# Routed slots with standing up weights, fetched for each slot from HBM

## The edit

The up products of a slot are turned around: the weights stand (128 x 128 blocks) and the 128 tokens of the slot move, so that the result has the features on the partitions and is not turned again before the down product. The up weights of a slot are no longer taken from the nine experts in SBUF at an address that a register gives, but fetched from HBM for each slot, in two halves (w1 and w2, 512 KB each), into two sets of fixed places that slots take in turn (`w_in` and the two `zpad` tensors, which are free in this stage). Of experts 1 to 8 only the down weights are loaded into their old place. The fetches of slots 0 and 1 are issued before the slots' rows. Two of the semaphores are left out, and one is shared with an earlier stage.

```diff
--- before.py
+++ after.py
@@ -168,7 +168,7 @@
 
         OWN = 3592 + 1024
         spare = expert_w[:, :, :].rearrange("p e n -> p (e n)")
-        EXPERT = 2 * DC * FF + FC * D
+        EXPERT, DOWN = 2 * DC * FF + FC * D, 2 * DC * FF
         arena_b = spare[:, 5 * EXPERT:5 * EXPERT + UNITS * T]
 
         class Stream:
@@ -301,8 +301,13 @@
         slot_rows = A.unit(19).rearrange("p (q d) -> p q d", q=2)
         slot_t = A.unit(10).rearrange("p (q c n) -> p q c n", q=2, c=DC)
         slot_out = A.unit(8).rearrange("p (q d) -> p q d", q=2)
-        slot_h, slot_g = [A.unit(13), A.unit(14)], [A.unit(15), A.unit(16)]
+        slot_h, slot_g = [A.unit(13), A.unit(14)], [A.unit(11), A.unit(12)]
         slot_g_t = [A.chunk(11, 4, 1), A.chunk(12, 4, 1)]
+
+        flat_in = w["w_in"][:, :, :].rearrange("p c n -> p (c n)")
+        flat_pads = [z[:, :, :, :].rearrange("p a b n -> p (a b n)") for z in zpads]
+        slot_w = [[z.rearrange("p (c n) -> p c n", c=DC) for z in of]
+                  for of in ([flat_in[:, 0:DC * FF], flat_in[:, DC * FF:2 * DC * FF]], [z[:, 0:DC * FF] for z in flat_pads])]
 
         x1_dram = nc.dram_tensor("x1_scratch", (TILES, P, DC, T), F32).ap()
         pooled_dram = nc.dram_tensor("pooled_scratch", (TILES, P, DC, T), F32).ap()
@@ -431,12 +436,11 @@
         pe_slot_t = signal("pe_slot_t", 2, before=2)
         slot_t_ready = signal("slot_t_ready", 2)
         pe_slot_h = further(pe_up, TILES - 1, 2)
-        pe_slot_u = signal("pe_slot_u", 2)
+        slot_w_in = [[signal(f"slot_w_in_{p}{which}", 16) for which in (0, 1)] for p in (0, 1)]
+        pe_slot_u = further(val_ready, TILES, 2)
         slot_tanh = further(h_tanh, TILES - 1, 2)
         slot_h_ready = further(h_read, TILES - 1, 2)
         slot_g_ready = further(g_ready, TILES - 1, 2)
-        pe_slot_g_t = signal("pe_slot_g_t", 2)
-        slot_g_t_ready = signal("slot_g_t_ready", 2)
         pe_slot_out = further(pe_down, TILES - 1, 2)
         slot_out_ready = signal("slot_out_ready", 2, before=1)
         pe_up_late = further(pe_slot_h, SLOT_PAIRS, FC)
@@ -621,15 +625,39 @@
                     sp.wait_ge(last_scattered.sem, 2 * NS * 16)
                     sp.wait_ge(sort_dve.sem, ORDER_STEPS)
                     for e in range(5, EXPERTS):
-                        sp.dma_start(expert_w[:, e, :], dram["expert_w"][e]).then_inc(late_expert_in.sem, 16)
+                        sp.dma_start(expert_w[:, e, DOWN:], dram["expert_w"][e][:, DOWN:]).then_inc(late_expert_in.sem, 16)
+
+            def slot_rows_of(n, p):
+                sp.dma_start(slot_rows[:, p, :], slot_in_dram[bass.ds(n, 1)].rearrange("a p d -> (a p) d")) \
+                    .then_inc(slot_rows_in[p].sem, 16)
+
+            def slot_weights_of(expert, p, which):
+                at = which * DC * FF
+                sp.dma_start(slot_w[p][which].rearrange("p c n -> p (c n)"),
+                             dram["expert_w"][bass.ds(expert, 1)][:, :, at:at + DC * FF].rearrange("a p n -> (a p) n")) \
+                    .then_inc(slot_w_in[p][which].sem, 16)
+
+            for p in (0, 1):
+                expert = sp.value_load(slot_expert[0:1, p:p + 1])
+                for which in (0, 1):
+                    slot_weights_of(expert, p, which)
             sp.wait_ge(scattered[0].sem, scattered[0].at(2, 0))
             sp.wait_ge(scattered[1].sem, scattered[1].at(1, 0))
-            with sp.Fori(0, SLOT_PAIRS) as i:
+            for p in (0, 1):
+                slot_rows_of(p, p)
+            with sp.Fori(0, SLOT_PAIRS - 1) as i:
                 for p in (0, 1):
-
-                    sp.wait_ge(pe_slot_t.sem, pe_slot_t.at(i, p - 1))
-                    sp.dma_start(slot_rows[:, p, :], slot_in_dram[bass.ds(i * 2 + p, 1)].rearrange("a p d -> (a p) d")) \
-                        .then_inc(slot_rows_in[p].sem, 16)
+                    expert = sp.value_load(slot_expert[0:1, bass.ds(i * 2 + 2 + p, 1)])
+
+                    sp.wait_ge(pe_slot_t.sem, pe_slot_t.at(i, p + 1))
+                    slot_rows_of(i * 2 + 2 + p, p)
+
+                    sp.wait_ge(pe_slot_h.sem, pe_slot_h.at(i, p + 1))
+                    slot_weights_of(expert, p, 0)
+                    sp.wait_ge(pe_slot_u.sem, pe_slot_u.at(i, p + 1))
+                    slot_weights_of(expert, p, 1)
+            for which in (0, 1):
+                sp.wait_ge(slot_w_in[1][which].sem, slot_w_in[1][which].at(SLOT_PAIRS, 0))
             sp.wait_ge(x2_stored[0].sem, x2_stored[0].at(1, 0))
             sp.wait_ge(x2_stored[1].sem, x2_stored[1].at(2, 0))
 
@@ -693,8 +721,9 @@
             pool.wait_ge(setup_dve.sem, DVE_ALL)
             for u in (0, 1):
                 pool.wait_ge(pe_temporal.sem, pe_temporal.at(PAIRS - 1, 1, u))
-            for e in range(5):
-                pool.dma_start(expert_w[:, e, :], dram["expert_w"][e]).then_inc(expert_in.sem, 16)
+            pool.dma_start(expert_w[:, 0, :], dram["expert_w"][0]).then_inc(expert_in.sem, 16)
+            for e in range(1, 5):
+                pool.dma_start(expert_w[:, e, DOWN:], dram["expert_w"][e][:, DOWN:]).then_inc(expert_in.sem, 16)
             slot_in_rows = slot_in_dram.rearrange("n p d -> (n p) d")
             slot_out_rows = slot_out_dram.rearrange("n p d -> (n p) d")
             pool.wait_ge(slots_zeroed.sem, 16)
@@ -897,8 +926,6 @@
             def slot_out_of(i, k):
 
                 q = k % 2
-                act.wait_ge(pe_slot_g_t.sem, pe_slot_g_t.at(i, k + 1))
-                a(slot_g_t[q], psum[:, 4, :].rearrange("p (c n) -> p c n", c=FC), ACT.Copy).then_inc(slot_g_t_ready.sem, 1)
                 act.wait_ge(pe_slot_out.sem, pe_slot_out.at(i, k + 1))
 
                 act.wait_ge(slot_stored[q].sem, slot_stored[q].at(i, 0))
@@ -2024,25 +2051,20 @@
                 ins.then_inc(pe_slot_t.sem, 1)
 
             def slot_up(i, k, which, done):
-                expert = pe.value_load(slot_expert[0:1, bass.ds(i * 2 + k, 1)])
+                q = k % 2
+                pe.wait_ge(slot_w_in[q][which].sem, slot_w_in[q][which].at(i, 16 * (k // 2 + 1)))
                 if which == 0:
                     pe.wait_ge(slot_t_ready.sem, slot_t_ready.at(i, k + 1))
-                add_up(psum[:, 2 * which + k % 2, :],
-                       [(slot_t[:, k % 2, c, :], routed_weight(expert, (which * DC + c) * FF, FF)) for c in range(DC)]) \
-                    .then_inc(done.sem, 1)
-
-            def slot_turn_g(i, k):
-                pe.wait_ge(slot_g_ready.sem, slot_g_ready.at(i, k + 1))
                 for m in range(FC):
-                    ins = nc.tensor.transpose(psum[:, 4, m * P:(m + 1) * P], slot_g[k % 2][:, m * P:(m + 1) * P],
-                                              w["ident"][:, :])
-                ins.then_inc(pe_slot_g_t.sem, 1)
+                    ins = add_up(psum[:, 2 * which + q, m * P:(m + 1) * P],
+                                 [(slot_w[q][which][:, c, m * P:(m + 1) * P], slot_t[:, q, c, :]) for c in range(DC)])
+                ins.then_inc(done.sem, 1)
 
             def slot_down(i, k):
                 expert = pe.value_load(slot_expert[0:1, bass.ds(i * 2 + k, 1)])
 
                 pe.wait_ge(slot_out_ready.sem, slot_out_ready.at(i, k))
-                pe.wait_ge(slot_g_t_ready.sem, slot_g_t_ready.at(i, k + 1))
+                pe.wait_ge(slot_g_ready.sem, slot_g_ready.at(i, k + 1))
                 add_up(psum[:, 6, 0:D],
                        [(slot_g_t[k % 2][:, m, :], routed_weight(expert, 2 * DC * FF + m * D, D)) for m in range(FC)]) \
                     .then_inc(pe_slot_out.sem, 1)
@@ -2050,7 +2072,6 @@
             def slot_step(i, k):
 
                 slot_up(i, k, 0, pe_slot_h)
-                slot_turn_g(i, k - 1)
                 slot_up(i, k, 1, pe_slot_u)
                 slot_turn(i, k + 1)
                 slot_down(i, k - 1)
@@ -2265,7 +2286,6 @@
             with pe.Fori(0, SLOT_PAIRS - 1) as i:
                 for k in (1, 2):
                     slot_step(i, k)
-            slot_turn_g(SLOT_PAIRS - 1, 0)
             slot_down(SLOT_PAIRS - 1, 0)
             shared_up(3, range(FC))
             shared_down(3)
```

## The program it belongs to

```python
def swiglu(x, w1, w2, w3):
    h = x @ w1
    return h * jax.nn.sigmoid(h) * (x @ w2) @ w3
gate_out = x @ gate_w                                # 8 experts
top_v, top_i = jax.lax.top_k(gate_out, 2)
masked = jnp.full_like(gate_out, -1e+20)
masked = masked.at[bi, si, top_i].set(top_v)
probs = jax.nn.softmax(masked, axis=-1)
w = jnp.where(chosen, probs, 0.0)
out = jax.vmap(one_expert, in_axes=(0, 0, 0, 2))(ew1, ew2, ew3, w).sum(0)   # one_expert: swiglu * w
out = out + swiglu(x, sw1, sw2, sw3)                 # the shared expert
...
x = x + _L0_attn_ref(_L0_cond_ref(x, ...))
x = x + _L0_ffn_ref(_L0_cond2_ref(x, ...), gate_w, ew1, ew2, ew3, sw1, sw2, sw3)
x = x + _L1_attn_ref(_L1_cond_ref(x, ...), ...)
x = x + _L1_ffn_ref(_L1_cond2_ref(x, ...), weight, bias)
```

## Where the time went without the edit

| | |
|---|---|
| time, median of 3 runs | 1286.47 us (1285.67 to 1292.1) |
| profiled execution, its own time | 1290.51 us |
| profiled execution, span | 1288.6 us |
| PE busy | 1012.8 us (79%) |
| PEld busy | 603.3 us (47%) |
| DVE busy | 773.7 us (60%) |
| ACT busy | 499.0 us (39%) |
| POOL busy | 68.9 us (5%) |
| moved by DMA | 67.55 MB, mean 52 GB/s |
| mean granted TensorE clock | 0.878 of full speed |

### Its profile

How to read it: one execution, slowest core, us unless ns; L and a number is a source line. 1 busy time by engine, 2 the same in 40 slices (tenths; PEclk the granted TensorE clock), 3 DMA queues, 4 the chain that set the end, 5 groups by cost and what they waited for, 6 DMA issues and landing times.

```text
span 1288.6 us, 16483 instructions
## 1 busy us (share of the span) xinstructions
PE 1012.8 (79%) x5282; PEld 603.3 (47%) x5283; DVE 773.7 (60%) x1484; ACT 499.0 (39%) x849; POOL 68.9 (5%) x77
## 2 busy tenths in 40 slices
PE   3996784879985859899899999994389954369964
PEld 1683232365942314644466666644157633236742
DVE  5665998453639994253232222226967776877876
ACT  1314685133036872311122222213437732356761
POOL 0000000000000000035000000045000000000000
PEclk9998787889987878899899999997679975678987
DMA  6000000124050002026111111155200002000000
GB/s 249 1 1 1 1 1 1 65 84 145 20 226 0 1 1 82 17 93 266 58 45 45 45 45 45 45 149 183 72 1 2 2 1 68 0 1 1 2 1 33
DMA packets 38410, 67.55 MB, mean 52 GB/s; under 512 B 8610, under 2 KB 28995, under 8 KB 36803
## 3 DMA queue, kind: packets, MB, share of 16 engines
q1 hardware_dynamic: 28930, 45.27, 10.6%
q0 software_dynamic: 3792, 16.26, 3.4%
q10 hardware_dynamic: 5616, 5.11, 1.2%
HBM read 44.73 MB, written 21.89 MB: 52 GB/s over the span
## 4 chain that ended last, share of the span: by engine, by line
PE 60%; DVE 26%; issue 7%; ACT 5%; SPq 2%; DVEq 0%; DMA 0%; ACTq 0%
PE psum L1774 38%; PE psum L1827 4%; PE psum L2141 3%; PE psum L2153 3%; DVE expert_w L1237 3%; DVE arena L1237 2%; PE psum L2014 2%; SPq L546 1%; PE psum L2171 1%; PE psum L2037 1%; PE psum L2134 1%; DVE arena L1323 1%; ACT expert_w L972 1%; DVE expert_w L1323 1%; PE psum L2022 1%
## 5 line engine op out<-in xcount | busy, mean ns | idle before, releaser
L1774 PE MATMUL psum<-expert_w,arena 128*128 x624 | 216.4, 490 | 4.2 <-DVE arena L1525 2.3
L1774 PEld LDWEIGHTS psum<-expert_w,arena 128*128 128x128 f32 x624 | 113.0, 191 | 51.9 <-issue 43.9
L1516 DVE SCALAR_TENSOR_TENSOR arena<-arena,psum 128x512 f32<-128x512 f32 x39 | 26.8, 687 | 129.1 <-ACT arena L895 129.1
L2097 PE MATMUL psum<-ident_b,arena 128*128 128x128 bf16 x64 | 7.4, 287 | 79.9 <-DVE arena L1041 61.8
L1774 PE MATMUL psum<-arena,w_in 128*128 128x512 f32 (+1 forms) x72 | 50.1, 841 | 15.2 <-DVE arena L1311 15.2
L905 ACT ACTIVATE arena<-psum 128x256 f32<-128x256 f32 x39 | 15.0, 384 | 118.8 <-PE psum L1774 118.8
L895 ACT ACTIVATE arena<-psum 128x512 f32<-128x512 f32 x39 | 23.3, 598 | 68.9 <-PE psum L1774 68.9
L1774 PE MATMUL psum<-arena,expert_w 128*128 128x512 f32 (+1 forms) x112 | 42.8, 542 | 7.0 <-DVE arena L1713 3.9
L1237 DVE SCALAR_TENSOR_TENSOR arena<-zpad_a,vecs,arena 128x512 f32<-128x512 f32 (+1 forms) x54 | 37.1, 746 | 17.3 <-ACT zpad_a L805 17.3
L1520 DVE SCALAR_TENSOR_TENSOR arena<-arena,psum 128x512 f32<-128x512 f32 x39 | 26.8, 688 | 32.3 <-PE psum L1774 32.3
L2097 PEld LDWEIGHTS psum<-ident_b,arena 128*128 128x128 bf16 x64 | 5.6, 129 | 83.0 <-DVE arena L1041 63.1
(11 more groups left out here) (555 smaller groups left out, 2221.3 us busy)
## 6 DMA issues: line engine op xcount, KB each, us to landing
expert_w<-in_expert_w POOLq DMA_DIRECT2D x5, 1536.0 KB, 13.2
expert_w<-in_expert_w SPq DMA_DIRECT2D x4, 1536.0 KB, 13.8
slot_in_scratch<-expert_w SPq DMA_DIRECT2D x1, 5120.0 KB, 18.6
arena<-slot_in_scratch SPq DMA_DIRECT2D x40, 128.0 KB, 2.0
slot_out_scratch<-arena ACTq DMA_DIRECT2D x39, 128.0 KB, 1.7
expert_w<-x_scratch SPq DMA_DIRECT2D x4, 512.0 KB, 5.5
expert_w<-in_cat_w SPq DMA_DIRECT2D x8, 256.0 KB, 3.4
x_scratch<-arena SPq DMA_DIRECT2D x3, 512.0 KB, 5.3
```

What stands on the lines that cost most here:

```text
L1516: v.scalar_tensor_tensor(slot_h[q], slot_h[q], 1.0, psum[:, q, :], ALU.add, ALU.mult) \
L1774: ins = mm(dst, lhs, rhs, start=k == 0, stop=k == len(pairs) - 1)
```

## On the chip

Run time stayed within half a per cent, down by 0.34%.

The changed kernel takes 1284.31 us (median of 20 runs, 1281.29 to 1289.64), the kernel before beside it 1289.63 us (20 runs, 1283.10 to 1294.02). The ratio is 0.9966, with a 95% interval of 0.9951 to 0.998: 0.34% or 4.4 us faster (this is also the difference of the means; the two medians lie 5.3 us apart). The profiled execution took 1289.64 us, the slowest of the twenty; its span is 1287.8 us.

The account below looks back on a forecast made before the run. The prediction took TensorE to bind the slot loop. It summed −11.7 us for 39 slots and +5 us at the loop's start to −6.7 us, so 1280 us, with a range of 1272 to 1300 us.

Parts of the forecast that it names:

- TensorE binds the loop, and only the cost of its passes counts: Slot loop: matmuls follow without a gap, 5.82 us a slot; work leaving ScalarE or VectorE is worth nothing.
- The four transposes save 0.44 us and the cut into passes of 128 columns costs 0.14 us, 0.30 us a slot: Each slot: gated block's transposes go, 0.44 us; 32 passes take 3.58 us against 3.44 us for eight; net 0.30 us saved.
- 39 × 0.30 = 11.7 us: Slot loop: saving 0.30 us in each of 39 slots gives 11.7 us.
- 1.31 MB a slot need no wait in the steady loop: Steady loop: at 400 GB/s the traffic takes 3.3 us of a 5.5 us period, asked for almost two periods ahead.
- The strongest way to the other side: Slot loop: at 197 GB/s fetches need 6.7 us a slot, 35 us over the loop; about 1325 us with the start.
- The four halves ahead of the first rows cost about 5 us at 400 GB/s: Loop's start: 2.1 MB for slots 0 and 1 queue before the first rows, about 5 us more idle TensorE.
- Nothing else changes: Whole kernel: the sum held only −11.7 us for the loop and +5 us for its start.
- The shorter loads of the other experts give nothing back: Expert loads: shortening them gains nothing, since they are not waited for.
- the start term: Loop's start: +5 us in the sum, for first rows waiting behind 2.1 MB of weights at 400 GB/s.

## Review

### Why the prediction had the direction and the mechanism, and too large a gain

The kernel became 4.4 us faster (0.34%), where 6.5 us (0.5%) had been forecast and over 0.5% had the largest chance; that did not come. The changed kernel's median lies 4.3 us from the forecast of 1280 us, of which 3.2 us are the kernel before itself, whose median is 1289.63 us over 20 runs and had been 1286.47 us over three.

The main cause of the small outcome: standing weights made a slot's period 0.30 us shorter (5.52 against 5.82 us), 11.0 us over the loop, and 6.9 us of it were given back ahead of the loop, where TensorE waits for the first rows behind the first weights. Three runs separate the two. With the four first fetches issued some 35 us earlier and all else equal, the wait fell from 11.7 to 4.8 us and the kernel took 0.9913 of the time before. With the products turned and no fetches at all it took 0.9921, with the fetches for each slot and the products as before it took 1.0079.

Point by point:

- *TensorE binds the loop, and only the cost of its passes counts.* Right. The period fell by the 0.30 us that TensorE's passes account for, which leaves nothing for the copy of the gated block that left ScalarE.
- *The four transposes save 0.44 us and the cut into passes of 128 columns costs 0.14 us, 0.30 us a slot.* Right: the period went from 5.82 to 5.52 us. A float32 pass of 128 columns with its own weight load took 1.78 / 16 = 0.111 us, as the rows of a later stage had shown in the kernel before. The Trainium skill, "TensorE: Matmul & The Clock Gate", section "LDWEIGHTS (loading the stationary operand)", gives the nanoseconds of a load as its columns over 1.2, an estimate of 0.107 us for 128. The trace agrees as to the rate, since loads and passes follow at 0.111 us, but not as to the length of one: the rows of the slots' weight loads last 0.192 us on the mean, and overlap.
- *39 × 0.30 = 11.7 us.* The loop measured 11.0 us, from the first turn to the last. Those are 39 intervals, since the fortieth slot's rows are turned too: 37 of them became 0.30 us shorter and the second 0.70 us (5.02 against 5.72 us), but the first became 0.82 us longer (7.82 against 7.00 us), mostly at 1.2 GHz.
- *1.31 MB a slot need no wait in the steady loop.* Right: 237 GB/s over the loop, a half landing in 3.8 to 4.6 us (medians of the three tensors that the halves go to), no idle time of TensorE before an up product in the steady loop. The strongest way to the other side, a fetch that does not keep up at 197 GB/s, took a rate that was what the queue had been asked for and not what it can do: the DMA engines were busy for only 0.59 of that stretch, and in this kernel they gave 409 GB/s in one.
- *The four halves ahead of the first rows cost about 5 us at 400 GB/s.* This is the step that failed, by size: the start cost 6.9 us. Counted from the sum of the third shared tile, the rows were asked for 2.65 us later (after 4.73 us and not 2.08 us), since SyncE issued four fetches, with two loads of an expert's number, before them, and the turn that waits came another 4.26 us later after their issue. These are not two prices, as the weights already moved while SyncE was issuing: from 609 to 617 us the DMA engines were busy for 0.94 of the time and moved 333 GB/s on the mean (with the third tile's store among it), 291 and 297 in the first half, 336 and 409 in the second. So what was mis-sized is the rate: 2.1 MB delayed the first turn by 6.9 us, which is 304 GB/s and not 400. How much of that a quicker issue would save, no run shows. The clock in the first slot is no part of it that can be told from chance: the first slot took 6.92 us behind a wait of 11.6 us and 6.85 us behind one of 4.8 us, in two kernels with the same passes.
- *Nothing else changes.* Not quite: the end of the stage, where a turn and a copy stood exposed in the last slot, became 1.4 us shorter (25.6 against 27.0 us), and was not in the sum. It offsets most of the 1.9 us that the start term lacked.
- *The shorter loads of the other experts give nothing back.* The profile after reached the third tile's sum 3.2 us earlier, but 1.0 us of it stood already ahead of these loads, and the profile of the kernel with the fetches and the old products, which has the same shorter loads, reached it only 0.6 us earlier. From the issue of the first of these loads to that sum it took 259.7 us before, 259.7 us in that kernel, 259.6 us in the change without its fetches inside the loop (shorter loads too), and 257.5 us in the full change and in the one with the earlier fetches. No gain is shown.

So the stage came out at +6.9 − 11.0 − 1.4 = −5.5 us, where −6.7 us had been forecast: 1.9 us from the start and 0.7 us from the loop, less the 1.4 us of the end. The remaining 1.1 us, to the 4.4 us of the ratio, is within its interval (2.6 to 6.3 us).

The order of the queue that made the rows wait is what the Trainium skill says in "DMA: Bandwidth & Descriptors", section "Queues, rings and completion order": on each DMA engine the descriptors of one issuing engine's ring are taken in ring order. The trace agrees: from the issue of the 128 KB of rows to the turn that waits for them it took 6.88 us behind the 2.1 MB and 2.62 us without them.

### What to carry to other kernels

When a loop trades resident data for data fetched ahead, look at the loop's first turn by itself: there the prefetch is a plain wait. Price it by the rate at such a place and not by the best that a trace shows: here 2.1 MB cost 6.9 us, 304 GB/s, where 400 GB/s had been reached elsewhere. Issue the first fetches as early as the places are free; here that was worth 6.8 us of 1288 (0.9913 against 0.9966 of the time before), more than the whole net gain of the change. Turning a product so that its result needs no transpose pays even at 128 columns a pass, as long as TensorE's passes are what the loop waits for.

### What the runs showed of the hardware that was not expected

- Fetches at 237 GB/s beside a TensorE without a gap cost nothing: the period of the turned products was 5.52 us with and without them, and that of the old products 5.82 us with and without them.
- How the clock stands when a wait ends differs between runs. After 4.8 us of waiting TensorE's first two transposes took 0.41 us in one run and 0.66 us in another, as the granted clock was 2.4 or 1.2 GHz at that moment; after 11.3 us and more they took 0.66 us each time. The first slot took 6.11 to 7.82 us among kernels of the same passes: in the shortest the clock is back on its way to 2.4 GHz by 614 to 616 us (0.81), 3 us behind its first turn, in the longest it is still 0.50 at 624 to 626 us, 5 us behind it.
- In the second layer's first pair, whose instructions no kernel changed, the profiles differ by up to 5.3 us (209.2 to 214.5 us), with other lengths of the spells at 1.2 GHz. One spell, some 80 us into it, lasted 10.2 us in the three profiles with fetches in the loop and 6.8 us in the three without; all spells together came to 91.6, 91.5 and 85.8 us with them and to 86.3 to 86.6 us without. Why is open.
